# The first tile of a fused attention and expert kernel gets an order of work of its own

**Trace summary.** The page is one execution under the profiler, slowest core; times in us unless marked ns, Lnnn a source line. Parts: engine busy times, 40 slices in busy tenths (PEclk is TensorE's granted clock), DMA queues, the critical chain, the costliest instruction groups (busy, mean ns, idle before and its releaser), DMA issues.

```text
span 3441.9 us, 39794 instructions; the slowest of 8 cores (3427.4 to 3441.9 us)
## 1 busy us (share of the span) xinstructions
PE 1712.9 (50%) x12144; PEld 955.2 (28%) x12144; DVE 1621.5 (47%) x3903; ACT 1850.0 (54%) x3372; POOL 1031.3 (30%) x1041
## 2 busy tenths in 40 slices
PE   3555454545545454544545545464554546455322
PEld 3332222323322232223323322232332323222100
DVE  1354546354453634445363454635446463554522
ACT  1256474655646465474645646465564746647333
POOL 0033233223323323323333333333332333333332
PEclk9777766767767677766767776677776767776655
DMA  9199999999999999999999999999999999999998
GB/s 183 34 166 169 173 169 171 171 168 174 169 174 170 167 175 169 175 168 176 169 169 174 167 174 168 171 172 169 173 169 172 168 167 176 169 171 170 170 170 139
DMA packets 157460, 573.69 MB, mean 167 GB/s; under 512 B 17856, under 2 KB 19904, under 8 KB 155584
## 3 DMA queue, kind: packets, MB, share of 16 engines
q0 software_dynamic: 149328, 550.57, 98.4%
q1 hardware_dynamic: 7920, 20.59, 1.8%
HBM read 1113.20 MB, written 8.39 MB: 326 GB/s over the span
## 4 chain that ended last, share of the span: by engine, by line
DMA 60%; DVE 12%; PE 12%; issue 9%; ACT 5%; POOL 2%; DVEq 1%; POOLq 0%; ACTq 0%; SPq 0%
DMA gb<-expd,fi 59%; PE psU L289 4%; DVE gb L577 2%; POOL gb L734 2%; PE psA L437 2%; ACT gb L481 2%; DVE diag L591 2%; DVE idx L668 1%; PE psA L263 1%; DVE val L664 1%; PE psA L345 1%; DMA relf<-reld 1%; PE psB L263 1%; PE psA L362 1%; DVE pk L684 1%
## 5 line engine op out<-in xcount | busy, mean ns | idle before, releaser
L481 ACT ACTIVATE gb<-gb 128x1024 bf16<-128x1024 bf16 x1024 | 1080.3, 1055 | 1330.8 <-DVE gb L577 1328.6
L734 POOL DMA_INDIRECT gb<-expd,fi x1024 | 1024.0, 1000 | 2376.2 <-PE psU L289 2039.0
L577 DVE TENSOR_TENSOR gb<-gb,xn 128x1024 bf16<-128x1024 bf16 x1024 | 708.6, 693 | 1423.6 <-DMA gb<-expd,fi 1392.4
L289 PE MATMUL psU<-gb,diag 128*128 128x512 bf16 x2048 | 727.9, 519 | 704.4 <-DVE diag L591 702.9
L289 PEld LDWEIGHTS psU<-gb,diag 128*128 128x128 bf16 x2048 | 236.4, 123 | 1116.3 <-issue 1043.9
L408 PE MATMUL psT<-ident,att 128*128 128x128 bf16 x768 | 84.7, 265 | 249.5 <-ACT att L472 214.1
L591 DVE TENSOR_TENSOR diag<-ident,hw 128x512 bf16<-128x512 bf16 x256 | 177.3, 693 | 43.0 <-DVE hw L582 39.6
L481 ACT ACTIVATION_READ_ACCUMULATOR gb<-gb 128x1 f32 x1024 | 192.0, 187 | 0.0
L263 PE MATMUL psA<-xT,wk 128*128 128x128 bf16 x1152 | 99.3, 266 | 91.9 <-ACT xT L472 91.9
L408 PEld LDWEIGHTS psT<-ident,att 128*128 128x128 bf16 x768 | 62.8, 119 | 290.6 <-issue 289.6
L345 PE MATMUL psA<-qe,picks 128*128 128x448 bf16 (+1 forms) x256 | 85.1, 463 | 116.9 <-ACT qe L472 116.9
(11 more groups left out here) (103 smaller groups left out, 2479.2 us busy)
## 6 DMA issues: line engine op xcount, KB each, us to landing
gb<-expd,fi POOLq DMA_INDIRECT x1024, 23.9
xr<-xh SPq DMA_DIRECT2D x18, 512.0 KB, 10.6
out<-xr SPq DMA_DIRECT2D x16, 512.0 KB, 9.0
wp<-wpd POOLq DMA_DIRECT2D x4, 1024.0 KB, 78.2
wk<-wkd POOLq DMA_DIRECT2D x2, 1024.0 KB, 17.0
wv<-wvd POOLq DMA_DIRECT2D x2, 1024.0 KB, 30.2
wq<-wqd POOLq DMA_DIRECT2D x2, 1024.0 KB, 44.1
wo<-wod POOLq DMA_DIRECT2D x2, 1024.0 KB, 56.8
```

The costliest lines, as they stand in the source:

```text
L289: m = e.matmul(psU[:, 512 * half:512 * (half + 1)], diag[:, 128 * (s % (2 * GS)):128 * (s % (2 * GS) + 1)], gb[:, 2048 * b + 1024 + 512 * ...
L481: e.activation(out=gd, in_=gd, func=AF.Copy, accum_out=hid[:, k:k + 1]).then_inc(*hid_ok.up((t, k)))
L577: e.tensor_tensor(out=gd, in0=gd, in1=xn[:, D * (t % 2):D * (t % 2 + 1)], op=AO.mult).then_inc(*dot_ok.up((t, k)))
L734: e.indirect_dma_start(out=gb[:, 2048 * b:2048 * (b + 1)], out_offset=None, in_=expd[:, :], in_offset=IndirectOffsetOnAxis(ap=fi[:, 64 * ( ...
```

**Starting point.**

- time, median of 3 runs: 3446.15 us (3444.78 to 3448.25)
- profiled execution, its own time: 3443.58 us
- its span, slowest core: 3441.9 us (cores: 3427.4 to 3441.9)
- busy: PE, DVE, ACT, POOL: 1712.9, 1621.5, 1850.0, 1031.3 us
- chain that ended last: DMA gb<-expd,fi 59% of the span
- queue of SyncE, first 30 us: 1.34 MB moved
- queue of SyncE, 30 to 70 us: 2.01 MB moved
- landing of all weights and keys: 91.9 us after its issue for the last of them, `keys`

**Reference program.**

```python
qkv = layernorm(x) @ w_qkv.T                        # q, k, v: 16 heads of 64
scores = (q @ k.T + rel(q @ rel_emb.T)) / 8         # masked to 0 <= i - j < 256
x = x + (softmax(scores) @ v) @ w_out.T
xn = rmsnorm(layernorm(x)) * norm_w
p = xn @ w_q.T                                      # 8 heads x 2 sides x 128
sim1, sim2 = p_side1 @ keys1.T, p_side2 @ keys2.T   # 256 keys a side
s1, i1 = top_k(sim1, 8); s2, i2 = top_k(sim2, 8)
fs, pk = top_k(all pairs s1 + s2, 8)                # 8 experts a head
hidden = gelu(xn . expert_down[fi]) * relu(fs)
x = x + sum(hidden * expert_up[fi])                 # 64 experts a token
```

**Modification.** The first query tile and its halo get lists of their own, `PE_1ST`, `ACT_1ST` and `DVE_1ST`, walked once ahead of slot 0; the tables serve the other 15 tiles as before. `x` of the query tile and its query weights are loaded first. The keys of the three tiles are computed in one matmul of 384 columns for each block of weights (`K3`), the values (`V3`) between the scores, and the first tile's probabilities have room of their own in the gather buffers, so that `av` runs after all the scores. `P0` and `P1` are copied out apart, and `sim0` and the choice of its two heads come before `P2` and `P3`. `picks`, `iota8`, `rel` and each quarter of the keys have a semaphore of their own, and the constants of the relative term come after the three tiles of `x`.

```diff
+    xl3, xt3 = gb[:, 0:3072], gb[:, 3072:6144]
+    prob3, probt3 = gb[:, 6144:12288], gb[:, 12288:18432]
...
+    PE_1ST = [("xT", 2), ("xT", 0), ("Q0", 2), ("xT", 1), ("Q1", 2), ("qE", 2), ("sh0", 2),
+              ("sh1", 2)] + [("K3", oo) for oo in range(4)] + [
+                  ("bi0", 2), ("bi1", 2), ("K3", 4), ("score", 0), ("K3", 5), ("score", 1),
+                  ("K3", 6), ("K3", 7)]
+    ACT_1ST = [("warm", 2), ("rs0", 2), ("xT", 2), ("rs0", 0), ("xT", 0), ("rs0", 1), ("xT", 1),
+               ("Q", 2), ("qE", 2), ("sh", 2), ("K3", 0), ("K3", 2), ("bi", 2), ("K3", 4),
+               ("exp", 0), ("K3", 6), ("exp", 1)]
+    DVE_1ST = [("warm", 2), ("ln", 2), ("xln", 2), ("ln", 0), ("xln", 0), ("rel", 2), ("ln", 1),
+               ("xln", 1), ("K3", 1), ("K3", 3), ("bi", 2), ("max", 0), ("K3", 5), ("max", 1),
+               ("K3", 7)]
+    for hp in range(8):
+        PE_1ST.append(("ptr", hp))
+        ACT_1ST.append(("ptr", hp))
+        if hp < 6:
+            PE_1ST += [("score", hp + 2), ("V3", hp)]
+            ACT_1ST.append(("exp", hp + 2))
+            DVE_1ST += [("max", hp + 2), ("V3", hp)]
+    PE_1ST += [("av", hp) for hp in range(8)]
+    PE_1ST += [(n, 2) for n in ("aoT", "out0", "out1", "xnT", "P0", "P1", "sim0", "P2", "P3", "sim1",
+                                "sim2", "sim3")]
+    ACT_1ST += [(n, 2) for n in ("aoT", "rs1", "xnT", "Pa", "Pb", "P1")]
+    DVE_1ST += [(n, 2) for n in ("av0", "av1", "h1a", "h1b", "xn", "top0", "top1", "best0", "fi0",
...
+            elif what == "K3":
...
+                for c in range(8):
+                    m = e.matmul(bank_of[bank][:, 0:384],
+                                 wk[:, wo0 + 512 * c:wo0 + 512 * c + 128],
+                                 xt3.rearrange("p (t c j) -> p t c j", t=3, c=8)[:, :, c, :],
+                                 start=(c == 0), stop=(c == 7))
...
+            elif what == "V3":
+                u, i = t % 3, t // 3
+                bank = ("V", "U0", "U1")[(t + 2) % 3]
...
     def gpsimd(e):
...
+        for i in range(2):
+            for j in range(4):
+                o = 1024 * j
+                e.dma_start(out=wq[:, 4096 * i + o:4096 * i + o + 1024],
+                            in_=wqd[i][:, o:o + 1024]).then_inc(*wq_in[i].up("all", 16))
+        for wts, src, into in ((wk, wkd, wk_in), (wv, wvd, wv_in), (wo, wod, wo_in)):
...
+        for i in range(4):
+            e.dma_start(out=wp[:, 4096 * i:4096 * (i + 1)],
+                        in_=wpd[i]).then_inc(*wp_in[i].up("all", 16))
+            e.dma_start(out=keys[:, 1024 * i:1024 * (i + 1)],
+                        in_=keysd[:, 1024 * i:1024 * (i + 1)]).then_inc(*keys_in[i].up("all", 16))
...
+        load_x(2)
+        e.dma_start(out=ident[:, :], in_=identd).then_inc(*ident_in.up("all", 16))
         load_x(0)
-        e.dma_start(out=ident[:, :], in_=identd).then_inc(*const_in.up("all", 16))
-        e.dma_start(out=iota8[:, :], in_=iotad).then_inc(*const_in.up("all", 16))
-        e.dma_start(out=picks[:, :], in_=pickd).then_inc(*const_in.up("all", 16))
+        load_x(1)
         e.dma_start(out=relf[:, :], in_=reld).then_inc(*rel_in.up("all", 16))
-        load_x(1)
-        load_x(2)
+        e.dma_start(out=picks[:, :], in_=pickd).then_inc(*picks_in.up("all", 16))
         load_mask(2)
+        w.wait_ge(*wk_in[1].at("all"))
+        e.dma_start(out=normw[:, :], in_=normwd).then_inc(*normw_in.up("all", 16))
+        e.dma_start(out=iota8[:, :], in_=iotad).then_inc(*iota_in.up("all", 16))
+        w.wait_ge(*wp_in[0].at("all"))
         load_mask(3)
```

More of the change, by code:

```diff
@@ L147, in ring @@
         return [Tally(nc, name + str(i), plan) for i in range(n)]
-    const_in = tally("const_in")
+    ident_in = tally("ident_in")
+    picks_in = tally("picks_in")
+    iota_in = tally("iota_in")
     rel_in = tally("rel_in")
@@ L156, in build_core_program @@
     wp_in = ring("wp_in", 4)
-    keys_in = tally("keys_in")
+    keys_in = ring("keys_in", 4)
     x_in = ring("x_in", 3)
@@ L161, in build_core_program @@
     y_out = ring("y_out", 3)
+    warm_ok = tally("warm_ok")
     rel_ok = tally("rel_ok")
@@ L175, in build_core_program @@
     v_out = tally("v_out")
+    k3_ok = tally("k3_ok")
+    k3_a = tally("k3_a")
+    k3_b = tally("k3_b")
+    v3_ok = tally("v3_ok")
+    v3_out = tally("v3_out")
     qe_ok = tally("qe_ok")
@@ new lines, in build_core_program @@
+    PE_1ST += [("av", hp) for hp in range(8)]
[3 more added lines that the diff above has]
+    DVE_1ST += [(n, 2) for n in ("av0", "av1", "h1a", "h1b", "xn", "top0", "top1", "best0", "fi0",
+                                 "top2", "top3", "best1", "fi1", "top4", "top5", "best2", "fi2",
+                                 "top6", "top7", "best3", "fi3")]
@@ new lines, in build_core_program, with xln_of, xt_of, prob_of @@
+    BY_PAIR = ("score", "max", "exp", "ptr", "av")
+    def xln_of(t):
+        return xl3[:, D * t:D * (t + 1)] if t < 3 else xn[:, D * (t % 2):D * (t % 2 + 1)]
+    def xt_of(t):
+        return xt3[:, D * t:D * (t + 1)] if t < 3 else xT[:, :]
+    def prob_of(t, hp):
+        return prob3[:, 768 * hp:768 * (hp + 1)] if t == 2 else \
+            prob[:, 768 * (hp % 2):768 * (hp % 2 + 1)]
+    def probt_of(t, hp):
+        return probt3[:, 768 * hp:768 * (hp + 1)] if t == 2 else \
+            probT[:, 768 * (hp % 2):768 * (hp % 2 + 1)]
@@ L238, in work, with sims_of @@
+    def sims_of(t, i):
+        return ([psU, psB] if t == 2 else [psB, psA])[i % 2]
+    def work(table, first):
+        for what, t in first:
+            if what in BY_PAIR:
+                yield (what, t), 2, 0
+            else:
+                yield what, t, 0
         for q in range(NQT):
@@ L249, in tensor @@
         free = {}
+        bank_of = {"V": psV[:, :], "U0": psU[:, 0:512], "U1": psU[:, 512:1024]}
         def take(*banks):
@@ L258, in leave, with proj @@
                 free[b] = until
-        def proj(dst, wts, blk, half, ok, key):
+        def proj(dst, wts, blk, half, xt, ok, key):
             for oo in range(4):
@@ L275, in turn @@
             leave(until, "T")
-        w.wait_ge(*const_in.at("all"))
-        for what, t, k in work(PE_AT):
+        w.wait_ge(*ident_in.at("all"))
+        for what, t, k in work(PE_AT, PE_1ST):
             if what == "slot":
@@ L285, in tensor @@
                     w.wait_ge(*y_ok.at(q - 1))
+                elif g == 0:
+                    take("U0", "U1")
                 for s in range(GS * g, GS * (g + 1)):
@@ L303, in tensor @@
                     take("A")
-                proj(psA, wk, i, i, k_ok, (t, i))
+                proj(psA, wk, i, i, xT, k_ok, (t, i))
                 leave(k_out.at(t), "A")
@@ L307, in tensor @@
                 i = int(what[1])
+                w.wait_ge(*xt_out.at(t))
                 w.wait_ge(*wq_in[i].at("all"))
@@ L310, in tensor @@
                     take("B")
-                proj(psB, wq, i, i, q_ok, (t, i))
+                proj(psB, wq, i, i, xt_of(t), q_ok, (t, i))
                 leave(q_out.at(t), "B")
+            elif what == "K3":
+                oo = t
+                bank = ("V", "U0", "U1")[oo % 3]
+                if oo == 0:
+                    for i in range(3):
+                        w.wait_ge(*xt_out.at(i))
+                w.wait_ge(*wk_in[oo // 4].at("all"))
+                take(bank)
+                wo0 = 4096 * (oo // 4) + 128 * (oo % 4)
+                for c in range(8):
[3 more added lines that the diff above has]
+                                 start=(c == 0), stop=(c == 7))
+                m.then_inc(*k3_ok.up(oo))
+                leave((k3_b if oo % 2 else k3_a).at(oo), bank)
+            elif what == "V3":
+                u, i = t % 3, t // 3
+                bank = ("V", "U0", "U1")[(t + 2) % 3]
+                w.wait_ge(*wv_in[i].at("all"))
+                take(bank)
+                for c in range(8):
+                    m = e.matmul(bank_of[bank],
+                                 xt3[:, 1024 * u + 128 * c:1024 * u + 128 * (c + 1)],
+                                 wv[:, 4096 * i + 512 * c:4096 * i + 512 * (c + 1)],
+                                 start=(c == 0), stop=(c == 7))
+                m.then_inc(*v3_ok.up(t))
+                leave(v3_out.at(t), bank)
             elif what in ("V0", "V1"):
@@ L338, in tensor @@
                 w.wait_ge(*qe_out.at(t))
+                w.wait_ge(*picks_in.at("all"))
                 if i == 0:
@@ L375, in tensor @@
                 take("AB"[hp % 2])
-                w.wait_ge(*k_out.at(t))
+                w.wait_ge(*((k3_b if hp % 2 else k3_a).at(hp) if t == 2 else k_out.at(t)))
                 w.wait_ge(*bias_a.at(t))
@@ L406, in tensor @@
                     for j in range(3):
-                        po = 384 * (2 * (hp % 2) + sub) + 128 * j
-                        m = e.transpose(out=psT[:, 384 * sub + 128 * j:384 * sub + 128 * (j + 1)],
```

(98 more changed lines are left out.)

18 lines of the change are left out of this document (4 added, 14 removed).

**Forecast.** The prediction took the DMA engines to bound the kernel from the first gather on. It put that gather at 62 + 30 + 33 = 125 us, 38 us earlier than before, and the kernel at 3408 us, between 3394 and 3421 us.

**After the run.** The edit saved 1.5% of the run time.

The changed kernel takes 3392.49 us (median of 4 runs, 3390.34 to 3396.8), the kernel before 3446.0 us beside it: a ratio of 0.9845, 95% interval [0.9833, 0.9858], or 53.5 us less. The profiled execution has spans of 3377.5 to 3391.6 us by core.

What follows compares the result with a forecast made beforehand.

Steps and rivals of the forecast that it cites:

- the first step of the prediction: From the first gather on, DMA engines bound the kernel; the gain is how much earlier that gather comes, 38 us.
- The first score at 62 us: Start of the first tile: first score at about 62 us instead of 98.10, behind SyncE's queue with picks at about 48.
- First score to the end of the last value product, 30 us: TensorE among the first tile's scores: the same 30 us as before, with values between the scores and products after them.
- Last product to first gather, 33 us: End of the first tile: 33 us from last value product to first gather, where it was 35.3 us.
- The two savings that the prediction named: Between last product and first gather: split copies and the two heads taken first save about 2 us.
- Nothing after it changes: After the first gather: the 1024 gathers keep 3.2 us each, filling 3278 us, since the steady tables are unchanged.
- The way to the other side: Gathers' pace worsens to 3.25 us each, eating the gain; kernel ends near 3460 us; chance of slower 0.02.

**Why the prediction was right in its mechanism and wrong in its size.**

**Main cause: the kernel is 53.5 us faster because its first gather starts 54.3 us earlier (means of the cores, 163.0 to 108.7 us), and what follows the first gather takes nearly the same time as before.** Most of that comes ahead of the scores: on the slowest cores the first score of the first tile starts at 51.29 us instead of 98.10. Over the kernel before, the changed one and six variants, the start of the first gather ranged from 108.7 to 163.0 us, and from there to the end it took 3272.0 to 3275.7 us every time. With all else as changed and the first gathers alone held back until all heads of the first tile were selected, they started 23.2 us later and the kernel took 19 us more, though no computing had moved. That the gain is the time by which the first gather comes earlier was the first step of the prediction, and it held. Its readings stand too, but for one detail: the page of the kernel before shows 8 tenths and not 9 for the DMA engines in its last slice.

**The size was 16 us short: 3408 us, in a range down to 3394, against 3392.49.** The prediction had put the first gather at 125 us, as 62 us to the first score, 30 us from there to the end of the last value product, and 33 us from there to the first gather. The slowest core shows 51.3 + 27.2 + 29.3 = 107.9 us. All three were too long, by 10.7, 2.8 and 3.7 us.

- *The first score at 62 us: the step that failed.* The prediction expected the queue of SyncE to be as slow as before and to bring `picks`, the 576 KB that the relative term needs, at about 48 us. It landed at 21.0 us. I had taken a queue's rate (1.34 MB in 30 us) as its own, when it depends on what the other queue sends. The change cut the query weights into quarters, GpSimd's packets fell from 7.4 to 2.3 KB on average, and SyncE's queue moved 2.33 MB in 30 us. With the query weights in two large transfers again it moved 1.70 MB, picks took 38.0 us to land instead of 17.5, the first score came at 59.44 us, the first gather 8.5 us later than in the changed kernel (mean of the cores), and the kernel took 3404.35 us. So about 8 of the 10.7 us are this. The Trainium skill, "DMA: Bandwidth & Descriptors", section "Queues, rings and completion order", says that a DMA engine takes turns between its queues packet by packet. These runs agree in direction, as SyncE's queue loses share beside long packets and gains it back when both are short; the two queues did not move equal numbers of packets (on the slowest cores 1248 of GpSimd to 1008 of SyncE with short ones, 462 to 727 with long ones), so turns of one packet each are not shown.
- *What gates the first score instead.* The query weights: each half of the query projection waited for them, the second until 28.43 us. Put behind keys and values they delayed the first gather by 28.4 us and the kernel by 25 us. That is the largest single part found. Before, the query tile waited for its two halo tiles, 18.0 and 17.6 us, after a start that the small table `relf` held until 29.64 us. With relf issued ahead of picks in the old kernel it landed 7 us earlier, and the first gather came 6.9 us earlier (3436.44 us against 3443.29, a ratio of 0.9987 whose interval just holds 1); relf was still the gate there, so how much its wait cost in all stays open. What the halo's turns cost by themselves was not tested.
- *First score to the end of the last value product, 30 us: 27.2.* The prediction took the values to cost TensorE as much as their overlap brings. In the trace a pair of heads takes 3.0 us with its block of values inside, where a pair took 3.8 us before without one. The granted clock of that stretch was 0.70 before and 1.00 in the changed kernel. With the values ahead of the scores the first gather came 12.2 us later and the kernel took 3402.63 us, twice the 5 to 6 us that I expected, in part for a reason that I had not counted: without the values TensorE pauses, and on the slowest core its granted clock falls from 1.00 to between 0.52 and 0.79, and the output projection behind takes 6.44 us instead of 3.61. The Trainium skill's page "TensorE: Matmul & The Clock Gate", Part 1, gives 1.2 GHz for the idle state and 2.4 GHz for the busy one, and advises an order that keeps TensorE from pausing; the granted clock in these windows agrees.
- *Last product to first gather, 33 us: 29.3.* The two savings that the prediction named, split copies and two heads first, were 2 us of estimate. The projection at full clock (3.61 us on the slowest core, 6.39 us before) is what it left out, 2.8 of the 3.7 us; it ran so on six cores, and took 5.30 us on the two others. The 0.9 us left over were not taken apart.
- *"Nothing after it changes": nearly.* The time from the first gather to the end was 3272.0 us before and 3275.7 us after, on the mean of the cores in one execution of each; a variant with the same early start took 3272.0 us, so this may be scatter. On the slowest core it grew from 3278.3 to 3283.7 us. There the twelve buffers were all fetched before the first came free: the thirteenth gather started 43.6 us after the first, where twelve gathers are 38 us of work, and the DMA share was 0.02 for 6 us. With the gathers held back that hole was gone. Two cores of the kernel before had a smaller one (41.4 and 41.5 us), so it did not come with the change. VectorE of the slowest core had gaps of 6.05 us in all between 118.87 and 126.14 us, in the selection of the third pair of heads; what caused them stays open, and not every core had them.
- *The way to the other side*, a pace of 3.25 us per gather instead of 3.2, did not come.

Three matmuls of 128 columns in place of each wide one changed neither the first gather (0.7 us) nor the time (3389.93 us): the keys of three tiles "at once" save no TensorE time. How the remaining microseconds divide among the new order's parts was not tested one by one, and the parts need not be additive. The place of the query weights, for one, can count only in an order that needs them first: in the kernel before, TensorE reached the query projection at 78.02 us, and the query weights had landed some 44 us after their issue.

**What to carry to other kernels.**

Where one resource is full from some point on, find what releases its first piece of work and put everything that this needs at the head of both the loads and the lists of the engines; here 54.3 us at that point gave 53.5 us at the end. A queue's rate read from one trace is not a property of the queue: when the change alters the transfers beside it, small loads can land much earlier or later, here after 17.5 or 38.0 us. Before moving matmuls together, look whether they were what kept TensorE's clock up for the stage behind.

**What the runs showed of the hardware that I had not expected.**

Cutting 2 MB of weights into eight transfers instead of two moved SyncE's 576 KB load from 38.0 to 17.5 us until landing, while the total traffic of the first 30 us stayed at 5.1 to 5.2 MB. And with six blocks of values of 1.7 us between the scores, the projection that follows ran in 3.4 to 3.6 us on six of eight cores and in 5.3 us on two; with the same blocks ahead of the scores it took 5.3 to 6.4 us on all eight.
